# Softplus sum, projection order and the last weighted sum in an attention and expert kernel

## The edit

For the images from the sixth on, the whole softplus sum (1024 columns) runs on VectorE; for the first five it runs whole on GpSimd. Before, each took a half. The projection of q and that of k are signalled apart, and the order on TensorE at the start of a step is: first sum of chunk 0, projection of q, second sum of chunk 0, `k1` and state, projection of k, projection of v. In every chunk `k1_product` comes after the two `kv_product`, and in chunk 1 `refine` too. The copy of the first choice into `rows` goes from VectorE to ScalarE. In the last stage the weighted sum is y0 + y1 (p1/p0), one instruction; p0 goes into the scale of the square on ScalarE (an operand in memory in place of a constant) and into the final scale by one more small instruction.

```diff
@@ -516,6 +520,8 @@
                 j, p, r = at
                 act.wait_ge(route, j * 10 + 5)
                 act.activation(top_all[:, bass.ds(tile_of(act, j), NT), :], top[:], ACT.Copy).then_inc(top_kept, 1)
+                act.wait_ge(meta, j * 2 + 1)
+                act.activation(rows[p][:, :, D + 1], topi[:, :, 0], ACT.Copy).then_inc(meta, 1)

             def step(at):
                 D_, E_, F, O, Q, W_, R = (at.get(k) for k in "DEFOQWR")
@@ -525,18 +531,17 @@
                 if F:

                     j, p, r = F
-                    act.wait_ge(qk_mm, j + 1)
                     wait(act, soft_sum, j)
-                    wait(act, soft_sum_k, j)
                     for k in range(2):
-                        act.activation(f_abs[:, k * S:(k + 1) * S], qk_ps[:, k * S:(k + 1) * S], ACT.Abs,
-                                       bias=b_qk[:, k:k + 1]).then_inc(soft_a, 1)
-                    for k, positive in enumerate((f_relu[:, 0:S], qk_ps[:, S:2 * S])):
-                        act.activation(positive, qk_ps[:, k * S:(k + 1) * S], ACT.Relu,
-                                       bias=b_qk[:, k:k + 1]).then_inc(soft_a, 1)
+                        act.wait_ge(qk_mm, j * 2 + k + 1)
+                        half = slice(k * S, (k + 1) * S)
+                        act.activation(f_abs[:, half], qk_ps[:, half], ACT.Abs, bias=b_qk[:, k:k + 1]).then_inc(soft_a, 1)
+                        positive = f_relu if on_gpsimd(j) else qk_ps
+                        act.activation(positive[:, half], qk_ps[:, half], ACT.Relu, bias=b_qk[:, k:k + 1]
+                                       ).then_inc(soft_a, 1)
                 guess(act, "aer", n)
                 if F:
-                    act.wait_ge(soft_a, j * 6 + 2)
+                    act.wait_ge(soft_a, j * 6 + 3)
                     act.activation(f_exp[:], f_abs[:], ACT.Exp, scale=-1.0).then_inc(soft_a, 1)
                     act.wait_ge(soft_a, j * 6 + 5)
                     act.activation(f_ln[:], f_exp[:], ACT.Ln, bias=1.0).then_inc(soft_a, 1)
@@ -632,37 +637,24 @@
             act.wait_ge(below_top, 1)
             act.activation(etop_all, etop_all, ACT.Exp).then_inc(exp_done, 1)

-            def scale_first(j, q, r):
+            def last(j, q):

                 p = q % 2
+                wait(act, newton["c"], (j - 1) * 4)
                 act.wait_ge(pc_done, j + 1)
-                act.wait_ge(y_in[q], r * 32 + 32)
-                wait(act, ys_done, (j - 1) * NT)
-                for c in range(2):
-                    act.activation(yp[p][:, c, :], y0[q][:, c, :], ACT.Copy, scale=pc[q][:, 2 * c:2 * c + 1]
-                                   ).then_inc(yp_done, 1)
-
-            def last(j, q, r, more=True):
-
-                p = q % 2
-                wait(act, newton["c"], (j - 1) * 3)
                 for c in range(NT):
                     act.wait_ge(ys_done, j * NT + c + 1)
-                    act.activation(squares[:, c, :], ys[q][:, c, :], ACT.Square, scale=D ** -0.5,
+                    act.activation(squares[:, c, :], ys[q][:, c, :], ACT.Square, scale=pc[q][:, c, 2:3],
                                    accum_out=var_c[p][:, c:c + 1]).then_inc(stat["c"], 1)
                 guess(act, "c", j, p)
-                if more:
-                    scale_first(j + 2, (q + 2) % RING, r + (q + 2) // RING)
-
-            for j in range(2):
-                scale_first(j, j, 0)
+
             for j in range(RING):
-                last(j, j, 0)
+                last(j, j)
             with act.Fori(1, B // RING - 1) as t:
                 for q in range(RING):
-                    last(RING * t + q, q, t)
+                    last(RING * t + q, q)
             for j in range(B - RING, B):
-                last(j, j % RING, j // RING, j < B - 2)
+                last(j, j % RING)

         @block.tensor
         def _(pe):
@@ -678,19 +670,31 @@
             pe.wait_ge(centre, 4)
             pe.matmul(st_ps[0:1, 0:D], b_v, w_oc[:], start=True, stop=False)
             pe.matmul(st_ps[0:1, 0:D], ones_row[0:1, 0:1], b_oc[:], start=False, stop=True).then_inc(bias_mm, 1)
-            def prefix(at, c):
-
+            def kv_sums(at, c, k):

                 if "M" not in at:
                     return
                 j, p, r = at["M"]
-                n = j * NT + c
                 before = j * PRODS[NT] + PRODS[c]
+                pe.wait_ge(outer, j * NT + c + 1)
+                wait(pe, m_prod, before - 2 + k)
+                if c == 0 and k == 1:
+                    if isinstance(j, int) and j == B - 1:
+                        idle_products(qk_ps, 5)
+                    wait(pe, o_done, j)
+                pe.matmul(kv_ps[k][:], tri_s, kv[c % 2][:, k * 512:(k + 1) * 512], start=True, stop=True
+                          ).then_inc(cum, 1)
+
+            def k_sums(at, c):
+
+                if "M" not in at:
+                    return
+                j, p, r = at["M"]
                 qt, kt = qk[p][:, c, 0:D], qk[p][:, c, D:2 * D]
                 if c == 0:
                     pe.wait_ge(v_sb, j + 1)
                     pe.wait_ge(qk_sb, j * 2 + 2)
-                wait(pe, m_prod, before - 2)
+                wait(pe, m_prod, j * PRODS[NT] + PRODS[c])
                 if c == 0:
                     wait(pe, m_whole, j * 2)
                 elif c == 2:
@@ -718,6 +713,11 @@
                     pe.matmul(st_ps[:, 0:HV], kt, vx[p][:, c, :], start=(c == 0), stop=True,
                               skip_group_check=True).then_inc(state_mm, 1)

+            def prefix(at, c):
+                kv_sums(at, c, 0)
+                kv_sums(at, c, 1)
+                k_sums(at, c)
+
             def rows_transposed(at):
                 j, p, r = at
                 pe.wait_ge(rows_done, j * NT + NT)
@@ -786,6 +786,10 @@
                 pe.wait_ge(first_table, 7)
                 pe.matmul(ex_ps, tri_s[0:E, E - 1:E], full_ge[:], start=True, stop=True)
                 pe.matmul(off_ps, full_col[:, 3:4], full_ge[:], start=True, stop=True).then_inc(first_mm, 1)
+
+            def projection_of(k):
+                pe.matmul(qk_ps[:, k * S:(k + 1) * S], w_qkv[:, k * D:(k + 1) * D], xnT[:], start=True, stop=True
+                          ).then_inc(qk_mm, 1)

             def rows_T(i, q, r):
                 pe.wait_ge(xg_in[q], r * 16 + 16)
@@ -800,16 +804,16 @@
                 filling = F and isinstance(F[0], int) and F[0] == 0
                 if not F and E_:
                     idle_products(kv_ps[1], 8)
+                kv_sums(at, 0, 0)
+                if F:
+                    pe.wait_ge(xnT_sb, F[0] + 1)
+                    wait(pe, qk_sb, F[0] * 2)
+                    projection_of(0)
+                kv_sums(at, 0, 1)
+                k_sums(at, 0)
                 if F:
                     j, p, r = F
-                    pe.wait_ge(xnT_sb, j + 1)
-                    wait(pe, qk_sb, j * 2)
-                    for k in range(2):
-                        m = pe.matmul(qk_ps[:, k * S:(k + 1) * S], w_qkv[:, k * D:(k + 1) * D], xnT[:],
-                                      start=True, stop=True)
-                    m.then_inc(qk_mm, 1)
-                prefix(at, 0)
-                if F:
+                    projection_of(1)
                     for c in range(NT):
                         m = pe.matmul(xv_ps[:, c * D:(c + 1) * D], xnT[:, c * P:(c + 1) * P], w_qkv[:, 2 * D:3 * D],
                                       start=True, stop=True)
@@ -982,6 +984,8 @@
                 j, p, r = at["M"]
                 hs = slice(k * 8, k * 8 + 8)
                 v.wait_ge(cum, 2 * (j * NT + c) + k + 1)
+                if k == 0:
+                    wait(v, m_red, j * NT + c - 1)
                 v.tensor_tensor(prod[c % 2][:, hs, 0:DH, 0:DH],
                                 kv_ps[k][:].rearrange("p (h e d) -> p h e d", h=8, d=DH),
                                 qk[p][:, c, 0:D].rearrange("p (h d) -> p h d", h=H)[:, hs, None, :]
@@ -1027,10 +1031,10 @@
                     v.scalar_tensor_tensor(x1[p][:, c, :], out_ps[:, c * D:(c + 1) * D], nw["aer"][:, 4, A_AT + c:A_AT + c + 1],
                                            xr[p][:, c, :], ALU.mult, ALU.add).then_inc(x1_done, 1)

-            def soft_plus_k(at):
+            def soft_plus(at):
                 j, p, r = at
                 hold(v, (soft_a, j * 6 + 6), (qkt_mm, j - 1), (cum, (j - 1) * NT * 2))
-                v.tensor_tensor(qkT[p][:, S:2 * S], f_ln[:, S:2 * S], qk_ps[:, S:2 * S], ALU.add).then_inc(soft_sum_k, 1)
+                v.tensor_tensor(qkT[p][:], f_ln[:], qk_ps[:], ALU.add).then_inc(soft_sum, 1)

             def logits_kept(at):
                 j, p, r = at
@@ -1055,8 +1059,6 @@
                 v.wait_ge(meta, j * 2 + 1)
                 v.tensor_tensor(hot, iota_ps[:, None, None, :].broadcast_to((P, NT, 2, E)),
                                 topi[:, :, 0:2, None].broadcast_to((P, NT, 2, E)), ALU.is_equal).then_inc(route, 1)
```

(87 more changed lines are left out.)

## What the kernel has to compute

```python
# x: (16, 512, 128); H = 16 heads of d = 8; E = 8 experts, TOP_K = 2
q, k = softplus(to_z(ln(x) @ Wq.T + bq)), softplus(to_z(ln(x) @ Wk.T + bk))
v = to_z(ln(x) @ Wv.T + bv)
kv = cumsum(k[:, :, :, None] * v[:, :, None, :], axis=1)
k1 = cumsum(k, axis=1)
out = einsum('zsD,zsDe->zse', q, kv) / sum(q * k1, axis=-1, keepdims=True)
x = x + layernorm(merge(out) @ Wo.T + bo)
# experts
probs = softmax(ln(x) @ gate_w.T);  p, idx = top_k(probs, 2)
y_k = gelu(ln(x) @ w1[idx_k] + b1[idx_k]) @ w2[idx_k] + b2[idx_k]
x = x + layernorm(y_0 * p_0 + y_1 * p_1)
```

## The kernel as it stood

| quantity | value |
|---|---|
| time, median of 3 (lowest to highest) | 653.12 us (653.06 to 656.46) |
| the profiled execution's own time | 652.71 us |
| its span | 650.9 us |
| busy over the span: PE, DVE, ACT, POOL | 85%, 77%, 72%, 67% |
| attention, 190 to 210 us: busy of 20 us, PE, DVE, ACT, POOL | 18.65, 18.92, 18.12, 17.66 us |
| last stage, 600 to 651 us: busy of 51 us, PE, DVE, ACT | 0, 45.02, 39.60 us; DMA share 0.74 |
| L712 PE `kv_ps` sum, x256 | mean 593 ns |
| L985 DVE `kv_product`, x128 | mean 683 ns |
| L1019 DVE `summed`, x64 | mean 1344 ns |

### One profiled run, no edit

The page is one execution under the profiler, slowest core; times in us unless marked ns, Lnnn a source line. Parts: engine busy times, 40 slices in busy tenths (PEclk is TensorE's granted clock), DMA queues, the critical chain, the costliest instruction groups (busy, mean ns, idle before and its releaser), DMA issues. The chain is left out here.

```text
span 650.9 us, 16177 instructions
## 1 busy us (share of the span) xinstructions
PE 552.0 (85%) x4038; PEld 450.2 (69%) x4039; DVE 502.6 (77%) x1610; ACT 470.3 (72%) x1513; POOL 438.7 (67%) x356
## 2 busy tenths in 40 slices
PE   7888899999999999999889999989999999993000
PEld 6645466566665656655579999979999999992000
DVE  4988899999999999999975756666555555553898
ACT  7987788998888898876376866545655565552895
POOL 0466666888888888888875777777776766663000
PEclk9999999999999999999999999999999999997555
DMA  9210031112222212111232333234332222223795
GB/s 351 69 32 17 1 98 62 43 62 83 75 77 73 68 34 82 62 62 58 89 105 58 101 88 90 83 91 127 107 91 73 63 69 74 72 65 104 234 289 161
DMA packets 53050, 59.32 MB, mean 91 GB/s; under 512 B 7389, under 2 KB 42338, under 8 KB 52737
## 3 DMA queue, kind: packets, MB, share of 16 engines
q1 hardware_dynamic: 44352, 41.60, 21.0%
q0 software_dynamic: 8640, 17.06, 7.9%
HBM read 31.98 MB, written 23.37 MB: 85 GB/s over the span
## 5 line engine op out<-in xcount | busy, mean ns | idle before, releaser
L1465 POOL DMA_INDIRECT ychoice<-f_abs,dest x142 | 157.2, 1107 | 65.7 <-issue 52.0
L1418 POOL DMA_INDIRECT bucket<-rows,slot x128 | 126.8, 991 | 34.9 <-issue 32.0
L1407 POOL TENSOR_TENSOR kv<-qk,vx 128x1024 f32<-128x1024 f32 x64 | 125.9, 1967 | 30.6 <-ACT qk L563 15.3
L712 PE MATMUL kv_ps<-kv,par 128*128 128x512 f32 x256 | 120.8, 593 | 0.0
L985 DVE TENSOR_TENSOR prod<-kv_ps,qk 128x512 f32<-128x512 f32 x128 | 84.0, 683 | 13.1 <-PE kv_ps L712 12.8
L1019 DVE TENSOR_REDUCE num<-prod 128x144 f32<-128x1152 f32 x64 | 86.0, 1344 | 0.5
L595 ACT ACTIVATE xgT_hi<-xv_ps 128x256 fp32r<-128x256 f32 x71 | 27.3, 384 | 77.8 <-PE xv_ps L794 77.7
L1307 DVE TENSOR_TENSOR f_abs<-small,prod 128x256 f32<-128x256 f32 x71 | 30.1, 424 | 54.7 <-PE small L893 54.4
L893 PE MATMUL small<-W,f_exp 128*128 x576 | 70.1, 274 | 0.7 <-DVE f_abs L1307 0.7
L893 PE MATMUL small<-W,f_ln 128*128 x560 | 68.1, 274 | 0.0
L893 PEld LDWEIGHTS small<-W,f_exp 128*128 128x128 f32 x576 | 67.3, 191 | 0.9 <-issue 0.9
(11 more groups left out here) (217 smaller groups left out, 1419.9 us busy)
## 6 DMA issues: line engine op xcount, KB each, us to landing
xe<-bucket SPq DMA_DIRECT2D x36, 132.0 KB
xn<-bucket SPq DMA_DIRECT2D x35, 132.0 KB
xe<-in_x SPq DMA_DIRECT2D x16, 256.0 KB, 3.5
xr<-in_x SPq DMA_DIRECT2D x16, 256.0 KB, 3.2
x_all<-x SPq DMA_DIRECT2D x16, 256.0 KB, 2.4
qkT<-ychoice SPq DMA_DIRECT2D x16, 256.0 KB, 3.3
out<-rows SPq DMA_DIRECT2D x16, 256.0 KB, 2.9
W<-in_wexp SPq DMA_DIRECT2D x1, 2584.0 KB, 11.0
```

The source lines that it names most:

```text
L712: pe.matmul(kv_ps[k][:], tri_s, kv[c % 2][:, k * 512:(k + 1) * 512], start=True, stop=True).then_inc(cum, 1)
L1407: gp.tensor_tensor(kv[c % 2][:].rearrange("p (h e d) -> p h e d", h=H, d=DH), qk[p][:, c, D:2 * D].rearrange("p (h d) -> p h d", h=H)[:, : ...
L1418: gp.indirect_dma_start(out=bucket, out_offset=bass.IndirectOffsetOnAxis(ap=slot[p][:, n:n + 1], axis=0), in_=rows[p][:, n // 2, :], in_of ...
L1465: gp.indirect_dma_start(out=ychoice, out_offset=bass.IndirectOffsetOnAxis(ap=dest[q][:, k:k + 1], axis=0), in_=yv[q][:, k, :], in_offset=N ...
```

## Measured

New time over old: 1.0237, so slower.

| quantity | before | after |
|---|---|---|
| time, median of 4 | 653.27 us | 669.82 us (666.87 to 672.05) |
| ratio, 95% interval | | 1.0237 (1.0212 to 1.0263) |
| span of the profiled execution | 650.9 us | 668.2 us |
| VectorE's wait for the sums in `kv_ps`, 90 to 290 us | 7.0 us | 17.8 us |
| usual step, from one o to the next (steps 4 to 14, without the two long ones after) | 19.25 us | 20.49 us |

The account below looks back on a forecast made before the run. VectorE was taken to set the pace; 0.7 us a step over eleven steps gave +8 us, the first five nothing, the last stage 0 to +1 us: 660 us, range 644 to 668 us.

Parts of the forecast that it names:

- first mechanism: Step start on TensorE: new order puts about 4.2 us before chunk 1's first sum; VectorE fills only 3.5 us.
- VectorE sets the pace: Attention part: VectorE is busy 18.92 of 20 us and waits almost only for TensorE's sum, 7.0 us in about ten steps.
- VectorE stands about 0.7 and 0.2 us in front of chunk 1: Attention steps: VectorE idles 0.7 us, then 0.2 us, before chunk 1, where refine filled that time before.
- 0.3 us is saved in chunk 0: Chunk 0 of a step: VectorE waits some 0.4 us before the second product, a saving of 0.3 us.
- The copy of 0.65 us that leaves VectorE: VectorE in a step: copy of 0.65 us goes, softplus sum of 0.67 us doubles, so its work stays nearly the same.
- the ranks come no sooner: Ranks from TensorE: they arrive no sooner, so part of the copy's 0.56 us is lost.
- Nothing for the first images: First five images, softplus sum not on VectorE: no change in time.
- 0 to +1 us for the last stage: Last stage: four squares an image give back what the removed scalings free, 0 to +1 us.
- The loop: Last stage: weighted sum, square, logarithm, exponential to the next image's Newton step stays; a scale from memory takes 392 ns, not 302.
- The way to the other side: TensorE runs far ahead, VectorE's 0.67 us wait a step vanishes, copy's time is saved, last stage saves 0.2 us an image: 643 us.

## Review

### Why the kernel got slower, and what the prediction had right and wrong

**The main cause is the place of one matrix product, and two more prices of nearly its size add to it.** The projection of k went behind the second sum of chunk 0, and that sum waits for o, the last operation of the step before on VectorE. VectorE then stands 0.71 us for the sums of chunk 1, in each of eleven steps. With this one product moved ahead of the second sum the usual step fell from 20.49 us to 19.87 us, and the kernel took 657.07 us in place of 669.82 us. That is 12.8 us, but not all of it is the stand: one long step less at a low clock (below) makes about 3.5 us of it, and the first three steps are shorter by 2.4 us in all; the eleven steps gained 6.8 us by the move itself. The second price is the softplus sum, 0.54 us a step: with it alone whole on VectorE a step took 19.79 us in place of 19.25 us. The third is two long steps at a low clock of TensorE, 3.1 us each. Over eleven steps the three make 6.8, 5.9 and 6.2 us; some 0.9 us in these steps is the rest of the new order, and the stretches outside of them gave 2.7 us back.

**The forecast was slower, 660 us in a range up to 668 us; measured were 669.8 us.** Direction and first mechanism were right, the size was too small by 10 us. Three things make the difference: the eleven steps lost 5.7 us more than forecast without any long one (13.7 for 8), the long steps lost 6.2 us more, and the stretches outside gave 2.7 us back. The steps one by one:

- *VectorE sets the pace, busy 18.92 of 20 us.* Half right. With the softplus sum alone whole on VectorE a step took 19.79 us, 0.54 us more, exactly what the instruction grew by. But work taken away is not given back in the same measure, see below.
- *VectorE stands about 0.7 and 0.2 us in front of chunk 1, and 0.3 us is saved in chunk 0; net 0.7 us a step.* The stands are right to 0.03 us (0.71 and 0.17). In chunk 0 VectorE was to wait 0.4 us and waits 0.67 us in one stand, before 0.65 us in two; its reduction starts 0.22 us sooner all the same (2.98 in place of 3.20 us behind o), where 0.3 us was forecast. With the order alone changed a step took 19.99 us in place of 19.25 us, 0.74 us more. But the way there is another: VectorE is 0.85 us late at the reduction of chunk 1 and, with the copy gone, 0.41 us at that of chunk 3, and then TensorE has the ranks 0.80 us later than before and VectorE waits for them. So that the price comes near the forecast is luck in part.
- *The copy of 0.65 us that leaves VectorE pays for the 0.54 us of softplus, so that the work stays the same.* This is the step that failed. With the order and the halves of the softplus sum put back and the copy on ScalarE, a step took 19.25 us, as before: the copy was worth nothing. VectorE came 0.46 us sooner to the end of the routing part, 0.12 us sooner to the reduction of chunk 3 and 0.06 us sooner past the ranks, because TensorE had its sums and ranks at the same time as before (to 0.01 us). The prediction said that the ranks come no sooner, and yet set the whole copy off against the softplus sum. Rightly 0.74 and 0.54 us add: 1.28 us, measured 1.24 us (20.49 less 19.25), times eleven 13.7 us in place of 8.
- *TensorE's clock was not in the sum at all.* Two of the eleven steps took 23.6 us, 3.1 us each above the others, with about 6.8 us at 1.2 GHz in each. Before there was none. The new order gathers TensorE's waits in one stand of 1.9 us, and 20 products that compute nothing, put into that stand, brought both steps back to 21.0 us or less and the kernel to 664.96 us, 4.9 us less. So the standing has a part in the fall, but it does not decide it alone: the same stand is in the usual steps too, and with the projection of k moved ahead it was still there in ten steps, of which one was long. That the fall hits just two of eleven equal steps is not explained by any run here.
- *Nothing for the first images, 0 to +1 us for the last stage.* The first two steps, with the sum on GpSimd and no scatter yet, gained: 33.90 us in place of 36.20 us, against +1.0 us until the first o, where TensorE's clock was at a mean of 0.96 in place of 1.00, and +0.7 us in the third step, which has the new order but not the sum on VectorE. The last stage did not get slower but 0.5 us faster (50.6 us in place of 51.1 us). The loop was seen rightly: weighted sum, square, logarithm, exponential, Newton step take 2.79 us an image before and after. The two scalings go, and the squares take 390 ns in place of 302 ns. The Trainium skill, page "ScalarE: Activation LUTs", section "What ACT_TABLE_LOAD costs", gives about 93 ns for each operand that is a pointer; the trace agrees, with 88 ns.

**Order and softplus sum together** cost 17.6 us (669.82 less 652.21), the order alone 8.9 us (661.06 less 652.21), the sum alone 6.1 us (658.32 less 652.21). What is left, 2.6 us, is about one more long step: the profiled executions had two with both, one with the order alone, none with the sum alone.

**The way to the other side** (TensorE so far ahead that VectorE's waits vanish, 643 us) failed at o. TensorE was ahead, and spent its lead standing 0.48 us for o and 1.9 us for the rows. VectorE's waits for the sums grew from 7.0 to 17.8 us in 200 us.

### What to carry to other kernels

An engine that works in order holds up everything behind an instruction that waits. So put work that needs nothing from the wait in front of it, where it fills the wait: here 0.86 us of projection on the wrong side of one wait cost 0.62 us in every step. Work taken off the busiest engine counts only as far as the results that it meets next come sooner too: here 0.56 us taken off gave nothing, and 0.54 us added cost 0.54 us. When an order gathers an engine's short waits into one long one, look at TensorE's clock in every step, not at its mean.

### What was not expected of the hardware

Two steps of eleven with the same instructions ran with 0.83 granted clock in their 20 us (3.1 us each), though TensorE was busy 17.8 of 20.6 us in the steps around them; with the stand of 1.9 us cut to 0.7 to 0.8 us none did. The copy of 128x4 numbers from unsigned integer to f32 shows 0.65 us on VectorE and 0.21 us on ScalarE; nothing here tells why.
